# A four-layer graph network on one core: loads and gathers of the setup in another shape and order

### What is the reference?

```python
edge_index = jnp.stack([src, dst])
x = _layernorm(x + _L0_gnn_ref(x, edge_index, ...))      # attention, 4 heads, with self-loops
x = _layernorm(x + _L1_gnn_ref(x, ..., src, dst))        # mean by degrees, then a product
x = _layernorm(x + _L2_gnn_ref(x, edge_index, edge_attr, ...))  # attention, 8 heads, edge features
x = _layernorm(x + _L3_gnn_ref(x, edge_index, ...))      # two graph convolutions

# inside the first layer
h = (x @ W).reshape(n, HEADS, C_HEAD)
e = a_src[src] + a_dst[dst]
...
msg = h[src] * alpha[:, :, None]
out = segment_sum(msg, dst)
```

### What does the change do?

The destinations come in by two transfers, of 96 and of 5 rows, in place of one of 101. GpSimd's row gathers no longer stand behind the four index ramps (iotas) that wait for the end of the self-loops: they wait for the turned sources, and the ramps follow after four units. The two fills of the sort's edge lists and the signal that lets SyncE load these lists stand ahead of the self-loops, and the wait for the stored table behind the making of the signs.

```diff
+DST_PARTS = ((0, TILE_ROWS // 16 * 16), (TILE_ROWS // 16 * 16, TILE_ROWS))
+IOTAS_AFTER = 4
+SOURCES = 2 + -(-NSC // 4)
...
         def _(sp):
-            sp.dma_start(tmp[0:TILE_ROWS, ...],
-                         ins["dst"].rearrange("(p t) -> p t", p=TILE_ROWS)).then_inc(s_load_dst, 16)
+            dst_rows = ins["dst"].rearrange("(p t) -> p t", p=TILE_ROWS)
+            for a, b in DST_PARTS:
+                sp.dma_start(tmp[a:b, ...], dst_rows[a:b, :]).then_inc(s_load_dst, 16)
...
-            pool.wait_ge(s_ready, READY["pass0"])
-            g.iota(pcol, ...); g.iota(v49, ...); two g.iota(step_row[:, a:b], ...)
+            def number_steps():
+                pool.wait_ge(s_ready, READY["pass0"])
+                g.iota(pcol, ...); g.iota(v49, ...); two g.iota(step_row[:, a:b], ...)
...
-            pool.wait_ge(s_table, TABLE_STORED[0])
+            pool.wait_ge(s_setup_dve, SOURCES)
             for n in range(KEPT):
+                if n == IOTAS_AFTER:
+                    number_steps()
                 if n == KEYS_AFTER:
                     gather_step_keys()
...
-            dve.wait_ge(s_load_dst, 16)
+            dve.wait_ge(s_load_dst, 16 * len(DST_PARTS))
...
                 make_onehots(q, q * GROUP)
+            chain(v.memset(sort_src[:, (SB - 1) * P:], 0))
+            chain(v.memset(sort_dst[:, (SB - 1) * P:], NO_NODE))
+            ready("sort")
             dve.wait_ge(s_wrap, 64)
...
-            chain(v.memset(sort_src[:, (SB - 1) * P:], 0))
-            chain(v.memset(sort_dst[:, (SB - 1) * P:], NO_NODE))
+            make_signs()
             dve.wait_ge(s_table, TABLE_STORED[0])
-            ready("sort")
-            make_signs()
             make_keys()
```

More of the change, by code:

```diff
@@ L383, in _ @@
         def _(sp):
-            sp.dma_start(tmp[0:TILE_ROWS, 0:16 * P // D + 1, :].rearrange("p a b -> p (a b)")[:, 0:16 * P].bitcast(I32),
-                         ins["dst"].rearrange("(p t) -> p t", p=TILE_ROWS)).then_inc(s_load_dst, 16)
+            dst_rows = ins["dst"].rearrange("(p t) -> p t", p=TILE_ROWS)
+            for a, b in DST_PARTS:
+                sp.dma_start(tmp[a:b, 0:16 * P // D + 1, :].rearrange("p a b -> p (a b)")[:, 0:16 * P].bitcast(I32),
+                             dst_rows[a:b, :]).then_inc(s_load_dst, 16)
             xv = ins["x"][0:(NB - 1) * P, :].rearrange("(w p) c -> p w c", p=P)
@@ L606, in _ @@
                 pool.wait_ge(mx_chain, 4 * STEPS + 1)
-            pool.wait_ge(s_ready, READY["pass0"])
[L609 to L612, removed]
+            def number_steps():
+                pool.wait_ge(s_ready, READY["pass0"])
+                g.iota(pcol, [[P, LCOLS]], base=0, channel_multiplier=1, allow_small_or_imprecise_dtypes=True).then_inc(s_const, 1)
+                g.iota(v49, [[NB, NV]], base=NB, channel_multiplier=0, allow_small_or_imprecise_dtypes=True).then_inc(s_const, 1)
+                for a, b in ((0, MORE_AT), (MORE_AT, LS)):
+                    g.iota(step_row[:, a:b], [[1, b - a]], base=0, channel_multiplier=0, allow_small_or_imprecise_dtypes=True).then_inc(s_const, 1)
             def gather_step_keys():
@@ L1773 @@
 READY = {n: i + 1 for i, n in enumerate(
-    ["tiles", "project0", "gmax", "widest", "far", "step_src", "step_lo", "step_hi", "self", "pass0",
-     "sort", "sorted", "pmax", "step_tiles", "step_rows", "list_keys", "listed", "roots", *_norm("n0"), *_norm("n1"),
+    ["tiles", "project0", "gmax", "widest", "far", "step_src", "step_lo", "step_hi", "sort", "self", "pass0",
+     "sorted", "pmax", "step_tiles", "step_rows", "list_keys", "listed", "roots", *_norm("n0"), *_norm("n1"),
      *_parts("h1"), "list1", *_norm("n2"),
```

### What did one profiled run look like?

How to read it: one execution, slowest core, us unless ns; L and a number is a source line. 1 busy time by engine, 2 the same in 40 slices (tenths; PEclk the granted TensorE clock), 3 DMA queues, 4 the chain that set the end, 5 groups by cost and what they waited for, 6 DMA issues and landing times.

```text
span 6816.8 us, 154026 instructions
## 1 busy us (share of the span) xinstructions
PE 5081.3 (75%) x41931; PEld 4357.1 (64%) x41932; DVE 4404.3 (65%) x12639; ACT 2281.9 (33%) x4114; POOL 3621.2 (53%) x3315
## 2 busy tenths in 40 slices
PE   2111556678878777399978888888888869998997
PEld 1111545567777677377767777777777757776776
DVE  5886888878888788733366666666666663334334
ACT  1000877754544444200044444444444430001000
POOL 3887888867777777000047777777777730000000
PEclk7555776755555555699979989899999969998998
DMA  3224767655454555288734444444444427885886
GB/s 69 58 62 68 258 239 259 250 164 140 137 138 134 140 139 133 87 268 267 237 89 117 117 117 117 117 117 117 117 117 117 117 68 247 267 268 174 268 267 206
DMA packets 768495, 1089.08 MB, mean 160 GB/s; under 512 B 347733, under 2 KB 489717, under 8 KB 768327
## 3 DMA queue, kind: packets, MB, share of 16 engines
q1 hardware_dynamic: 637196, 842.53, 38.9%
q0 software_dynamic: 131232, 245.82, 16.1%
HBM read 847.73 MB, written 240.15 MB: 160 GB/s over the span
## 4 chain that ended last, share of the span: by engine, by line
POOL 46%; PE 27%; issue 14%; DVE 10%; SPq 1%; DMA 1%; ACT 1%; DVEq 0%; POOLq 0%; ACTq 0%
POOL gath L639 23%; POOL kept_rows L629 23%; PE ps L840 14%; PE ps L856 10%; DVE qp L1343 2%; DVE qp L1344 2%; PE ps L668 2%; PE ps L741 1%; PE ps L657 1%; POOL tab L618 0%; SPq L389 0%; DVE tab L1639 0%; DVE tmp L1137 0%; DVE node L1141 0%; DVE node L1134 0%
## 5 line engine op out<-in xcount | busy, mean ns | idle before, releaser
L629 POOL DMA_INDIRECT kept_rows<-table,src_s x1616 | 2000.5, 1238 | 541.3 <-issue 513.2
L639 POOL DMA_INDIRECT gath<-table,src_s x1616 | 1549.9, 959 | 551.9 <-issue 492.1
L715 PE MATMUL ps<-msg,onehot_f 128*128 128x101 f32 (+1 forms) x6464 | 1295.0, 364 | 42.1 <-DVE msg L1523 20.7
L715 PEld LDWEIGHTS ps<-msg,onehot_f 128*128 128x128 f32 x6464 | 1152.6, 268 | 112.6 <-DVE msg L1523 95.3
L840 PE MATMUL ps<-qp,tab 128*128 128x288 bf16 x6120 | 849.1, 287 | 141.4 <-DVEq L1066 141.3
L1608 DVE TENSOR_REDUCE msg<-ps 128x96 f32<-128x288 f32 x873 | 399.5, 458 | 814.4 <-PE ps L856 735.8
L947 ACT ACTIVATE onehot_f<-onehot 128x512 f32<-128x512 bf16 x808 | 888.2, 1100 | 0.0
L1095 DVE TENSOR_TENSOR acc<-acc,ps 128x101 f32 (+1 forms) x3232 | 826.9, 256 | 39.4
L840 PEld LDWEIGHTS ps<-qp,tab 128*128 128x128 bf16 x6120 | 599.9, 98 | 294.7 <-issue 142.1
L951 ACT ACTIVATE msg<-logit 128x16 f32<-128x16 f32 (+1 forms) x808 | 179.7, 222 | 1810.1 <-DVE logit L1721 1130.0
L689 PE MATMUL ps<-ident_bf,onehot 128*128 128x128 bf16 x3232 | 401.1, 263 | 508.3 <-DVE onehot L1074 486.2
(11 more groups left out here) (269 smaller groups left out, 6612.1 us busy)
## 6 DMA issues: line engine op xcount, KB each, us to landing
tab<-alist SPq DMA_DIRECT2D x612, 320.0 KB, 3.2
tab<-alist SPq DMA_DIRECT2D x576, 256.0 KB, 3.6
alist<-tmp SPq DMA_DIRECT2D x280, 512.0 KB, 3.7
fetch<-kept_rows SPq DMA_DIRECT2D x202, 400.0 KB
gath<-fetch SPq DMA_DIRECT2D x404, 200.0 KB
eattr<-in_edge_attr SPq DMA_DIRECT2D x1616, 48.0 KB
onehot_f<-alist SPq DMA_DIRECT2D x153, 288.0 KB, 3.2
onehot_f<-alist SPq DMA_DIRECT2D x144, 256.0 KB, 3.7
```

What stands on the lines that cost most here:

```text
L629: pool.indirect_dma_start(kept_rows[:, n % 2, t, :], None, table[0], bass.IndirectOffsetOnAxis(ap=src_s[:, s:s + 1], axis=0)).then_inc(gat ...
L639: pool.indirect_dma_start(gath[:, q * GROUP + j, 0:2 * D], None, table[1], bass.IndirectOffsetOnAxis(ap=src_s[:, s:s + 1], axis=0)).then_i ...
L715: m = mm(ps[:, 6 + q % 2, t * PITCH:t * PITCH + width], onehot_f[:, q, t, :], source(t), start=True, stop=True)
```

### How long did it take before?

| | |
|---|---|
| time, median of 3 runs (lowest to highest) | 6827.54 us (6823.32 to 6831.7) |
| profiled execution, its own time | 6818.57 us |
| span of the profiled execution | 6816.8 us |
| busy: TensorE / VectorE / GpSimd / ScalarE | 75% / 65% / 53% / 33% |
| chain that ended last: GpSimd / TensorE / issue / VectorE | 46% / 27% / 14% / 10% |

### What was predicted before the run?

The prediction took VectorE's chain to set the pace in the first 140 us, with later work hanging on it. Terms of 23, 5.4 and 0 us summed to 28 us, from 6827.5 to 6799 us; range 6788 to 6808.

### Faster or slower?

The kernel needs nearly the same time, 0.41% less.

The changed kernel took 6799.97 us (median of 7 runs, 6794.94 to 6806.09), the kernel before 6827.54 us: a ratio of 0.9959, 95% interval 0.9949 to 0.997. That is 28 us less, within 20 to 35 us. The profiled execution of the changed kernel took 6794.94 us, its span is 6793.2 us, 23.6 us shorter than the span shown before; the busy shares lie within a point of those before (75%, 65%, 54% and 34%), so the work itself hardly changed.

What follows compares the result with a forecast made beforehand.

Steps and rivals of the forecast that it cites:

- First term: VectorE's wait for the destinations: 96 rows land within 7 us, projection's first product near 34 instead of 57, 23 us gained.
- Second term: Key making's wait for the edge lists: issued some 10 us earlier, beside the self-loops, they should be there, 5.4 us gained.
- Third term: GpSimd's row gathers start some 20 us earlier but only reach the store at the sort's end sooner: 0 us.
- The shift reaches the end whole: GpSimd stays nearly full to the end of the first pass, so a shift of the sort should reach the end whole.
- The way to end slower: x stays held, gathers stretch 10 us of VectorE at the self-loops by 80%: some 8 us more, 6836 us; slower 0.02.

### Why was the prediction right?

The main cause of the gain is the destinations' transfer. In 101 rows it ran on one DMA engine of 16 (share 0.06, 27 GB/s) and kept VectorE waiting for 36.6 us; in 96 + 5 rows it was there after 7.2 us. With this split alone, and nothing else of the change, the kernel took 6798.77 us against 6818.57 on the same chip (0.9966, 0.9951 to 0.998); with everything but the split it took 6823.0 us (0.9987, 0.9969 to 1.0004), no gain clear of the scatter. In the trace of the split alone the key gathers start 25.3 us sooner than before and the span is 23.7 us shorter. In 53 + 48 rows, also two transfers, one engine worked alone from 13 us on and the destinations came at 24.4 us, so the number of rows decides. The Trainium skill says the same in "DMA: Bandwidth & Descriptors", section "Why a DMA increments its semaphore by 16 and not by 1": a transfer goes to the largest number of engines up to 16 that divides the outer dimension of both its sides. By that rule 101 and 53 rows get one engine, and 96 rows get 16. The traces agree, with their share of 0.06 while 101 or 53 rows come in alone.

Point by point:

- **First term, 23 us up to the projection's first product: right, 25.4 us (26.7 in a second pair of traces).** The way there was right, in that the projection hangs on small loads held behind x; two sizes in it were off and partly cancelled, which is luck. The hold of x's last rows was put to end at 17 to 19 us and ended at 11.25, since x too had been late by the slow transfer (its first issue stood 8.14 us and now stands 0.89). From the hold's end to the first product 15.9 us were carried over from before, and it took 20.3 (11.25 to 31.54); a second trace of the kernel before has 18.8 for it, and 15.9 is the lowest of all eight traces.
- **Second term, 5.4 us by edge lists that come ahead of the self-loops: right in mechanism, 6.2 to 6.3 us in size up to key making.** The wait was 5.41 us before and is gone. From the turned sources to key making the kernel before took 29.8 us (30.5 in a second trace), the changed one 23.5 (24.3). The part not foreseen has nothing to do with loads: GpSimd's ramps used to run beside two small steps of VectorE, which took 2.06 us there (0.41 and 1.65) and take 0.34 away from them; the two fills, now ahead of the self-loops with a wait of 0.96 us behind them, took about half of that back. What this term adds at the end is not shown: the split alone has a ratio of 0.9966, and the whole change has 0.9959 and 0.9966 in its two measurements.
- **Third term, 0 for the earlier row gathers: right for the gathers themselves.** They start 47 us sooner and still wait for the same store (6.03 us against 5.66). With them put back behind the self-loops the kernel took 6801.85 us (0.9968, 0.9954 to 0.9982), which can't be told from the whole change; they then started 25.9 us later than in the changed kernel and the key gathers 3.6 us later. The visible use of the new order is the ramps' move just named, and it gives part back: beside the sort, where the ramps now run, a VectorE step of 0.59 us took 2.54. The way to end slower, by gathers that stretch VectorE's self-loops by 80%, did not come, and no run shows that figure: from the first step of the self-loops to the signs VectorE took 10.05 us with gathers beside it and 10.06 us without.
- **The shift reaches the end whole: nearly, and only between executions that agree in one long gather.** The first two traces seemed to lose 28 of 30.9 us in the build of the lists, because one row gather took 37 us in the changed kernel and 1.8 in the one before. It took 37 us in the second trace of the kernel before as well. Where both had it, the spans differ by 26.5 us after 32.4 us at the key gathers; where neither had it (the kernel before, and the split alone) by 23.7 after 25.3. The median of all runs fell by 28 us, the very sum of the prediction, and that is in part luck: the terms together gave 31.7 us at key making, not 28, and some of it was lost further on.

What stays open: whether the changed kernel meets that long gather more often than the one before. It stood in both of its traces, in one of two of before, and in two of the four variants (not with the split alone, and not with 53 + 48 rows). In the five traces that have it, GpSimd had waited 5.0 us or more for the store just ahead of it, in the three others 2.9 us or less; no run tested whether that wait is the cause. A build of the lists without it took 808 to 811 us, with it 823 to 838 us, so it costs the build 12 to 29 us, up to as much as the change gives. How much of that reaches the end is open too: the shortest span of the eight traces, 6786.8 us (the row gathers put back), has it.

### What carries over to other kernels?

Look at the DMA share ahead of the first instruction: a share of one sixteenth while everything waited meant one engine at work here, and a row count that 16 divides, with the few rows left over in a transfer of their own, costs one more issue and here was worth 0.3%. Such a transfer can also hold the issues behind it: with 101 rows on one engine the two issues of x stood 8.14 and 31.49 us, with the split 0.89 and 8.46. With 53 rows on one engine only the second was held, 0.88 and 26.26 us. Before a gain is called lost further on, take a second trace of both kernels, since one stall that comes and goes can be as large as the gain.

### What did the runs show of the hardware that was not expected?

A gather issued by GpSimd can stand still for as long as VectorE runs compares without a pause: 37.0 us in five traces, ending within a microsecond of the last compare's end, while its neighbours beside the same compares take 1.97 us and those without them 0.94. In the trace followed, the compares ended because the stores of the lists stood in SyncE's order behind that of the gathered unit; they ran 54 in a row in all five, and 86 in the three others. The Trainium skill's page "SBUF — State Buffer", section "Who interferes with whom", counts a two-input instruction like this compare among those that contend with GpSimd's reads alone, and infers that the making of descriptors is not held up by it; here the gathers as a whole were, by 1.97 against 0.94 us. A gather also reads its row numbers (src_s), so it may be these reads that wait; no run separates the two.

The reverse also shows: two VectorE steps of 7 elements per partition took 1.07 and 1.65 us beside GpSimd's ramps, and 0.17 us each without them. The same page says that VectorE and GpSimd share one port pair that is given to one of them for a whole instruction. The traces agree with that much: the two steps ended at 108.70 and 110.39 us, each 0.02 to 0.03 us behind the end of a ramp. Seven steps of one element just ahead of them, beside the same ramps, took 0.15 us each and were not held.
